# Where VectorE adds the last four chunks of exponentials in the last attention layer: behind the next unit's diagonal of maxima

## The chip, the core and the metric

The kernel runs on one core of a Trainium2 chip. The core has a matrix engine (TensorE, PE in the rows; its weight loads are the rows of PEld), VectorE (DVE), ScalarE (ACT), GpSimd (POOL) and a queue for transfers (SP). Each engine works through its own list of instructions in order and waits on semaphores for the others. [...]

The metric is the device time of one execution in microseconds (us), the median of several runs; less is better.

## The reference

Four layers, each a cross attention to the same context (8 batches of 1500 rows) and a feed-forward part, each added to `x`. The change lies in the attention of the last layer, 16 heads of 64 for 56 queries per batch:

```python
def _L3_xattn_ref(x, latents, ...):
    xn, latn = _layernorm(x, ln1_w, ln1_b), _layernorm(latents, ln2_w, ln2_b)
    q = latn @ Wq
    kv = jnp.concatenate([xn, latn], axis=1) @ Wkv
    k, v = jnp.split(kv, 2, axis=-1)
    ...
    weight = jnp.einsum('bhld,bhnd->bhln', q * scale, k * scale)
    weight = jax.nn.softmax(weight.astype(jnp.float32), axis=-1).astype(weight.dtype)
    out = jnp.einsum('bhln,bhnd->bhld', weight, v)
    return out.transpose(0, 2, 1, 3).reshape(b, l, INNER) @ Wo
x = x + _L3_xattn_ref(ctx_1024, _layernorm(x, axis=-1), ...)
x = x + _L3_ffn_ref(_layernorm(x, axis=-1), ...)
```

All arithmetic is in fp32.

## The kernel before

The last attention layer is cut into 16 **units**: half of the heads (8 heads x 56 queries = 448 columns) of one batch. The 1556 keys of a unit are 13 **chunks**: twelve of 125 keys and one of 56. A chunk's scores lie with the keys on the partitions, so the largest score of a query has to be found across chunks and then across partitions.

The work is ordered by hand, as **slots**. In slot u (functions `slot` of `unit_pe`, `unit_act`, `unit_dve`) the engines prepare the exponentials of unit u, make the scores of unit u+1 and weigh the values of unit u-1:

- TensorE multiplies keys by queries (L1021, `score`), two matmul records a chunk, into one of three PSUM banks in turn. ScalarE copies each bank to `SU`, a view of the buffer `ST` (L1689).
- VectorE takes the maximum over chunks into `ACC` as copies arrive (L2142, L2147, L2150, `chunk_max`) and folds the two halves together (L2155, `join_max`).
- TensorE waits for that at the next slot and turns the 448 columns of maxima in four transposes (L1036, `maxima_turn`, into PSUM bank `TR` 0). VectorE reduces them (L2169, `column_max`) and multiplies the result into a diagonal matrix `DG` (L2161, `diagonal`). TensorE, two chunks of scores further on, multiplies ones by `DG`, which spreads the maxima over all partitions (L1043, `maxima_spread`, bank `TR` 1).
- VectorE subtracts the spread maxima from the scores, in three pieces (L2177, `shift` 0, 1 and 2, the last with the 56-key chunk, L2181); ScalarE takes the exponentials of each piece (L1695, L1698, `exps`). Between pieces 1 and 2 VectorE writes the output of unit u-2 (L2189, a reciprocal, and L2192, `output`).
- The sum of the exponentials needs all 13 chunks added. GpSimd adds chunks 4 to 7 to chunks 0 to 3 into `EA`, a view of the buffer `mats` (L776), and then the 56-key chunk (L779). VectorE adds chunks 8 to 11 (L2234, semaphore `joined3`). TensorE sums the four columns of `EA` over the partitions one slot later (L1069, `sums`, which waits for `joined3`); ScalarE copies the sums out (L1713), and TensorE spreads them (L1076, `sums_spread`).
- TensorE weighs the values with the exponentials of unit u-1 in three parts (L1057, `weigh`). Every fourth slot, when two batches are complete, it also projects the output (L1085, `project`), which waits for VectorE's output of the same slot.

TensorE's list for one slot is: `weigh` part 0 (unit u-1), `maxima_turn` (u), scores 0 and 1 (u+1), `maxima_spread` (u), scores 2 and 3, `sums` (u-1), `sums_spread` (u-2), `weigh` part 1, scores 4 to 7, `project` in some slots, `weigh` part 2, scores 8 to 12. After unit 15 a drain slot finishes what is left.

Of the kernel before, what the change touches and what calls it, by code (L numbers as in the profile page):

```python
# [12 lines left out]
ALU = mybir.AluOpType  # L13
# [6 lines left out]
CH, CK = 12, 125  # L20
# [163 lines left out]
def megakernel(nc, A, scratch, normal, out):  # L184
    ctx = ExitStack()
    with ctx:
# [5 lines left out]
        def S(name):  # L192
            if name not in sems:
                sems[name] = ctx.enter_context(nc.semaphore(name))
            return sems[name]
# [72 lines left out]
        SU = ST[:, :, :].rearrange("p u (c n) -> p u c n", n=UNIT)  # L268
# [23 lines left out]
        EA = mats[0:CK, 0:4 * UNIT].rearrange("p (c n) -> p c n", c=4)  # L292
# [88 lines left out]
        def stand(eng, sem, value):  # L381


            eng.wait_ge(sem, value)
            eng.sem_inc(S("turns"), 1)
# [1573 lines left out]
        def _(dve):  # L1959
# [166 lines left out]
            def unit_dve():  # L2126
# [8 lines left out]
                def chunk_max(cnt, ring, c, vp, last):  # L2135

                    _, n = ring.next()
                    if c % 2 == 0 and c < CH or c == 1:
                        return
                    dve.wait_ge(used, n)  # L2140
                    if c == 3:
                        last[0] = cnt.mark(dve.tensor_tensor(ACC[0:CK, vp, :, :], SU[0:CK, vp, 0:2, :],  # L2142
                                                             SU[0:CK, vp, 2:4, :], ALU.max))
                        return
                    dve.wait_ge(chain, last[0])
                    if c == CH:
                        last[0] = cnt.mark(dve.tensor_tensor(ACC[0:NQ, vp, 0, :], ACC[0:NQ, vp, 0, :],  # L2147
                                                             SU[0:NQ, vp, CH, :], ALU.max))
                        return
                    last[0] = cnt.mark(dve.tensor_tensor(ACC[0:CK, vp, :, :], ACC[0:CK, vp, :, :],  # L2150
                                                         SU[0:CK, vp, c - 1:c + 1, :], ALU.max))

                def join_max(vp, last):
                    dve.wait_ge(chain, last[0])
                    dve.tensor_tensor(ACC[0:CK, vp, 0, :], ACC[0:CK, vp, 0, :], ACC[0:CK, vp, 1, :], ALU.max)\  # L2155
                       .then_inc(S("chunk_max3"), 1)

                def diagonal(values, name):


                    dve.tensor_tensor(DG[:, :, :],  # L2161
                                      ident[0:PAIR, 0:PAIR].rearrange("p (a n) -> p a n", a=1)
                                      .to_broadcast([PAIR, 4, PAIR]),
                                      values[:, :].rearrange("p (j a) -> p j a", a=1).to_broadcast([PAIR, 4, PAIR]),
                                      ALU.mult).then_inc(S(name), 1)

                def column_max(cnt, u):
                    dve.wait_ge(S("max_turned3"), u + 1)
                    dve.wait_ge(chain, cnt.mark(dve.tensor_reduce(  # L2169
                        rmx[:, :], TR[0:PAIR, 0, 0:4 * CK].rearrange("p (j k) -> p j k", j=4), X_AX, ALU.max)))  # L2170
                    diagonal(rmx, "diag_made3")

                def shift(u, up, p):
                    if p == 0:
                        dve.wait_ge(S("max_spread3"), u + 1)
                    w = SU[0:CK, up, 4 * p:4 * p + 4, :]
                    ins = dve.tensor_tensor(w, w, TR[0:CK, 1, 0:UNIT].rearrange("p (a n) -> p a n", a=1)  # L2177
                                            .to_broadcast([CK, 4, UNIT]), ALU.subtract)
                    if p == 2:
                        w = SU[0:NQ, up, CH, :]  # L2180
                        ins = dve.tensor_tensor(w, w, TR[0:NQ, 1, 0:UNIT], ALU.subtract)  # L2181
                    ins.then_inc(S("shifted3"), 1)

                def output(cnt, u, pair, half, up, whole=False):

                    o = (PO, PM)[up][:, 0:UNIT]
                    dve.wait_ge(S("sums_spread3"), u + 1)
                    stand(dve, S("y_ready3"), pair + PRIME)
                    dve.wait_ge(chain, cnt.mark(dve.reciprocal(RB, TR[:, 0, 0:UNIT])))  # L2189
                    if whole:  # L2190
                        dve.wait_ge(S("weighed3"), UNITS + WEIGHED)
                    dve.tensor_tensor(QB[:, 8 * up:8 * up + 8, half, 0:NQ], o.rearrange("p (h q) -> p h q", q=NQ),  # L2192
                                      RB.rearrange("p (h q) -> p h q", q=NQ), ALU.mult).then_inc(out_made, 1)

                def add(cnt, pair, bank=0):

                    dve.wait_ge(S("y_ready3"), pair + 1 + PRIME)
                    xb = X[:, bass.ds(pair, 1), :].rearrange("p a d -> p (a d)")
                    dve.tensor_tensor(xb, TR[0:ROWS, bank, 128:256], xb, ALU.add).then_inc(S("tail3"), 2)

                def slot(cnt, ring, i, s):
                    u, b = 4 * i + s, 2 * i + s // 2
                    first, last = isinstance(u, int) and u == 0, isinstance(u, int) and u == UNITS - 1
                    drain = isinstance(u, int) and u == UNITS
                    complete = s == 5
                    prep = not (isinstance(b, int) and b >= NB - 1)
                    running = {}

                    def maxima(c):
                        if not last:  # L2210
                            chunk_max(cnt, ring, c, (s + 1) % 2, running)

                    second = first or isinstance(u, int) and u == 1
                    if drain:
                        output(cnt, u - 2, i, 1, s % 2)
                        output(cnt, u - 1, i, 1, (s - 1) % 2, True)
                        add(cnt, i, 1)
                        return
                    column_max(cnt, u)
                    shift(u, s % 2, 0)  # L2220
                    shift(u, s % 2, 1)
                    if not second:
                        output(cnt, u - 2, i, (s - 2) // 2, s % 2)
                    shift(u, s % 2, 2)
                    for c in range(10):
                        maxima(c)
                    if complete:
                        add(cnt, i)
                    for c in range(10, chunks):
                        maxima(c)  # L2230
                    if not last:
                        join_max((s + 1) % 2, running)
                    stand(dve, S("added3"), u + 1)
                    dve.tensor_tensor(EA, EA, SU[0:CK, s % 2, 8:12, :], ALU.add).then_inc(S("joined3"), 1)  # L2234
                    if prep and s % 2 == 0:
                        ring.k += SKIPPED

# [2 lines left out]
                for c in range(chunks):  # L2240
                    chunk_max(cnt, ring, c, 0, running)
                join_max(0, running)
                slot(cnt, ring, 0, 0)
                slot(cnt, ring, 0, 1)
                base, n0, turn = n[0] + cnt.k, ahead(), per_turn()
                assert ring.k == n0
                for i in range(0, NB // 2 - 2):
                    cnt, ring = Count(i * MARKS + base), Ring(i * turn + n0, 0)
                    for s in range(2, 6):
                        slot(cnt, ring, i, s)  # L2250
                    assert cnt.k == MARKS, cnt.k
# [281 lines left out]
            dve.wait_ge(S("xn_ready"), 7)  # L2533
            ln_dve(7, XN, XN2)
            unit_dve()
            ln_dve(8, X, XN)
            dve.wait_ge(S("xn_ready"), 9)
# [29 lines left out]
```

## Time and profile before

| what | value |
|---|---|
| median of 3 runs | 1892.15 us (1891.13 to 1893.76) |
| the profiled execution | 1888.77 us |
| its span, first to last instruction | 1887.1 us |
| TensorE busy | 1706.1 us (90% of the span) |
| VectorE busy | 1392.4 us (74%) |
| ScalarE busy | 1032.0 us (55%) |
| GpSimd busy | 687.5 us (36%) |
| mean granted TensorE clock | 0.97 |

A row of the timeline gives when a group of like instructions starts, how long it runs, the engine, the line, what is written and read, and in brackets how long the engine was idle before it and what ended that. The end of a matmul is modelled, so gaps on TensorE are read from the starts of its weight loads. The last attention layer fills the span from about 1467 to 1878 us.

### The profile page before, as it was taken

Reading aid. Unit: us, or ns where it says so; the run is one execution under the profiler, and the core shown is the slowest. Engines: PE = TensorE matmul, PEld = TensorE weight load, DVE = VectorE, ACT = ScalarE, POOL = GpSimd, SP = SyncE. Lnnn points to the kernel's source line nnn. Section 1 sums busy time; section 2 is a strip of 40 time slices with the busy share of each in tenths; the row PEclk is TensorE's granted clock in tenths of the full one; section 3 lists DMA queues with packets and bytes.
Section 4 is the critical chain, followed back from the end, with each engine's and each line's share of the span. In section 5 each row is a group of like instructions: output and inputs, shape, how many; then the busy total and the mean of one; then the engine's idle time right before and its main releaser. Section 6 shows DMA issues by size and latency. Waiting matters only on the chain.

```text
span 1887.1 us, 31033 instructions
## 1 busy us (share of the span) xinstructions
PE 1706.1 (90%) x11584; PEld 991.3 (53%) x11584; DVE 1392.4 (74%) x2345; ACT 1032.0 (55%) x1518; POOL 687.5 (36%) x324
## 2 busy tenths in 40 slices
PE   4999999989999998698888889898889899999998
PEld 3666666646666666354444444454456444444443
DVE  3666666356555632899999999999964688787886
ACT  4556666556666652455555455555553655555552
POOL 3000031035244201476667666666711132222221
PEclk9999999999999998799999999999978999999999
DMA  3100125011111201001102021020110000000000
GB/s 109 50 34 34 40 76 127 18 50 64 69 50 55 79 18 53 22 11 62 63 9 72 1 71 61 12 72 1 55 60 23 1 33 33 33 33 22 31 13 5
DMA packets 24144, 81.47 MB, mean 43 GB/s; under 512 B 3717, under 2 KB 10935, under 8 KB 24001
## 3 DMA queue, kind: packets, MB, share of 16 engines
q1 hardware_dynamic: 20976, 71.94, 11.2%
q0 software_dynamic: 3024, 7.60, 1.5%
q8 instruction: 93, 1.52, 0.3%
q14 instruction: 51, 0.41, 0.1%
HBM read 60.86 MB, written 18.66 MB: 42 GB/s over the span
## 4 chain that ended last, share of the span: by engine, by line
PE 53%; DVE 21%; issue 13%; POOL 6%; ACT 5%; SPq 0%; DMA 0%; DVEq 0%; POOLq 0%; ACTq 0%
PE TR L905 9%; PE PS L889 7%; PE PS L1021 6%; DVE m L2283 5%; PE PO L923 4%; POOL ST L728 3%; PE PM L1057 3%; POOL ST L732 3%; PE PS L853 3%; DVE VV L2287 3%; DVE ACC L2287 2%; PE PO L1057 2%; DVE ST L2014 2%; PE TR L1467 2%; PE TR L817 2%
## 5 line engine op out<-in xcount | busy, mean ns | idle before, releaser
L728 POOL TENSOR_SCALAR ST<-ST,limit 128x1500 f32<-128x1500 f32 x54 | 219.5, 4065 | 201.9 <-DVE limit L2347 201.9
L817 PE MATMUL TR<-ones,ident 128*128 128x448 f32 x434 | 198.2, 588 | 39.3 <-DVE VV L2319 32.0
L905 PEld LDWEIGHTS TR<-ident,ST 112*125 112x125 f32 x1536 | 191.1, 188 | 60.7 <-issue 58.8
L905 PE MATMUL TR<-ident,ST 112*125 112x112 f32 x1536 | 220.2, 279 | 0.7 <-ACT ST L1610 0.7
L1610 ACT ACTIVATE ST<-TR 125x448 f32<-125x448 f32 x256 | 138.6, 542 | 149.2 <-PE TR L905 149.2
L1689 ACT ACTIVATE ST<-PS 125x448 f32<-125x448 f32 (+1 forms) x208 | 112.6, 543 | 165.7 <-PE PS L1021 161.5
L2283 DVE MAX8 m<-VV 128x8 f32<-128x750 f32 x224 | 203.0, 928 | 0.1
L1601 ACT ACTIVATE ST<-ST,least_r 112x1500 f32<-112x1500 f32 x128 | 196.7, 1537 | 5.9 <-DVE least_r L2014 5.8
L732 POOL TENSOR_TENSOR ST<-ST 128x1500 f32<-128x1500 f32 x54 | 181.7, 3365 | 15.1 <-POOL ST L728 14.8
L600 POOL TENSOR_TENSOR QP<-ACC,hm 128x672 f32<-128x672 f32 x15 | 19.6, 1306 | 445.9 <-PE PS L889 343.9
L1021 PE MATMUL PS<-QP,KTT 128*125 128x448 f32 (+1 forms) x416 | 173.0, 552 | 4.2 <-ACT ST L1689 3.4
L1245 PE MATMUL PS<-KTT,QP 128*128 128x500 f32 x336 | 161.3, 618 | 9.5 <-ACT ST L1809 9.5
L2014 DVE CUSTOM_DVE_ANT_0 ST<-PS,MM 112x1500 f32<-112x1500 f32 x64 | 110.1, 1721 | 63.9 <-PE PS L889 63.9
L2014 DVE CUSTOM_DVE_ANT_1 ST<-PS,none 112x1500 f32<-112x1500 f32 x64 | 110.1, 1721 | 63.8 <-PE PS L889 62.8
L776 POOL TENSOR_TENSOR mats<-ST 125x1792 f32<-125x1792 f32 x16 | 65.8, 4111 | 235.5 <-ACT ST L1695 235.5
L817 PEld LDWEIGHTS TR<-ones,ident 128*128 128x128 f32 x434 | 79.8, 198 | 131.0 <-issue 68.7
L1809 ACT ACTIVATE ST<-PS 128x1500 f32<-128x1500 f32 x56 | 79.5, 1420 | 123.6 <-DVE VV L2319 123.6
L889 PE MATMUL PS<-KTT,QP 32*112 32x500 f32 x768 | 140.9, 623 | 4.0 <-DVE least_r L2014 3.2
L2026 DVE COPY ST<-TR 125x448 f32<-125x448 f32 x128 | 79.8, 624 | 83.2 <-PE TR L905 82.3
L2287 DVE MATCH_REPLACE8 VV<-m,VV 128x750 f32<-128x750 f32 x140 | 129.0, 924 | 0.0
L923 PE MATMUL PO<-ST,VV 125*17 125x112 f32 x3072 | 123.3, 263 | 0.0
L1861 ACT ACTIVATE ST<-TR 125x512 f32<-125x512 f32 x168 | 94.5, 600 | 47.1 <-PE TR L1259 47.1
(349 smaller groups left out, 3123.0 us busy)
## 6 DMA issues: line engine op xcount, KB each, us to landing
NAT<-in_ctx SPq DMA_DIRECT2D x20, 750.0 KB
CT<-ctx_transposed SPq DMA_DIRECT2D x12, 750.0 KB, 10.8
ctx_transposed<-CT SPq DMA_DIRECT2D x8, 750.0 KB, 3.4
ctx_normal<-NAT SPq DMA_DIRECT2D x8, 750.0 KB
NAT<-ctx_normal SPq DMA_DIRECT2D x8, 750.0 KB
ctx_transposed<-QB SPq DMA_DIRECT2D x8, 750.0 KB, 9.7
KTT<-ctx_transposed SPq DMA_DIRECT2D x8, 750.0 KB, 4.2
VV<-ctx_normal SPq DMA_DIRECT2D x8, 750.0 KB
```

The lines of the kernel that those rows point to most:

```text
L728: pool.tensor_scalar(P[:, k % 2, :], SC[:, k % 2, :], limit[:, k % 2:k % 2 + 1], None, ALU.is_ge).then_inc(S("reached"), 1)
L732: pool.tensor_tensor(P[:, k % 2, :], P[:, k % 2, :], E[:, :], ALU.mult).then_inc(S("p_ready2"), 1)
L817: pe.matmul(o, ident[:, :], ones[:, 0:1].to_broadcast([128, T]), start=True, stop=True)
L889: mm = pe.matmul(PS[0:PAIR, n, 0:500], QP[rows_, par, at:at + PAIR], KTT[rows_, par, n * 500:(n + 1) * 500], start=True, stop=True)
L905: mm = pe.transpose(TR[0:CK, (k + r) % 2, m * PAIR:(m + 1) * PAIR], RP[0:PAIR, k % RING, c * CK:(c + 1) * CK], ident[0:PAIR, 0:PAIR])
L923: mm = pe.matmul(PO[QUAD * m:QUAD * m + VW, 0:PAIR], VP[0:CK, par, 4 * r + m, j, :], PR[0:CK, k % 2, 4 * r + m, :], start=(r == 0), stop=( ...
L1021: pe.matmul(o, KTT[:, par, c * CK:c * CK + size(c)], QP[:, par, half * UNIT:(half + 1) * UNIT], start=True, stop=True).then_inc(made, 1 + ...
L1245: mm = pe.matmul(PS[:, n, 0:500], QP[:, par, 128 * j:128 * j + 128], KTT[:, par, n * 500:(n + 1) * 500], start=True, stop=True)
L1601: act.activation(RP[0:PAIR, k % RING, :], RP[0:PAIR, k % RING, :], ACT.Exp, scale=-1.0, bias=least_r[:, k % RING:k % RING + 1]).then_inc(S ...
L2014: dve.tensor_tensor_reduce(out=RP[0:PAIR, k % RING, :].rearrange("p (n x) -> p n x", n=ROLLS), in0=PS[0:PAIR, 0:ROLLS, 0:500], in1=mask, s ...
L2283: return mark(dve.max(into[:, 8 * r:8 * r + 8], of))
L2287: return mark(dve.match_replace(out=of, in_to_replace=found[:, 8 * r:8 * r + 8], in_values=of, imm_value=LOWEST))
```

## The change

The add of chunks 8 to 11 (L2234 before, a new function `add_last` after) leaves the end of slot u. It stands in slot u+1 instead, behind `column_max`, which ends in the diagonal, and ahead of the three shifts. In the drain slot it stands first, where it stood in effect before.

```diff
+                def add_last(u, up):
+
+                    stand(dve, S("added3"), u + 1)
+                    dve.tensor_tensor(EA, EA, SU[0:CK, up, 8:12, :], ALU.add).then_inc(S("joined3"), 1)
+
...
                     if drain:
+                        add_last(u - 1, (s - 1) % 2)
                         output(cnt, u - 2, i, 1, s % 2)
                         output(cnt, u - 1, i, 1, (s - 1) % 2, True)
                         add(cnt, i, 1)
                         return
                     column_max(cnt, u)
+                    if not first:
+                        add_last(u - 1, (s - 1) % 2)
                     shift(u, s % 2, 0)
                     shift(u, s % 2, 1)
...
                     if not last:
                         join_max((s + 1) % 2, running)
-                    stand(dve, S("added3"), u + 1)
-                    dve.tensor_tensor(EA, EA, SU[0:CK, s % 2, 8:12, :], ALU.add).then_inc(S("joined3"), 1)
```

VectorE's list where one slot passes into the next, before (`mats<-mats,ST` is the add, `rmx<-TR` the reduction, `DG` the diagonal, `ST<-ST,TR` the shifts):

```order
L2147 TENSOR_TENSOR ACC<-ACC,ST 56x448
L2155 TENSOR_TENSOR ACC<-ACC 125x448
L2234 TENSOR_TENSOR mats<-mats,ST 125x1792
L2169 TENSOR_REDUCE rmx<-TR 112x4
L2161 TENSOR_TENSOR DG<-ident,rmx 112x448
L2177 TENSOR_TENSOR ST<-ST,TR 125x1792 x2
L2189 RECIPROCAL XNT<-TR 128x448
```

And the same place after:

```order
L2147 TENSOR_TENSOR ACC<-ACC,ST 56x448
L2155 TENSOR_TENSOR ACC<-ACC 125x448
L2169 TENSOR_REDUCE rmx<-TR 112x4
L2161 TENSOR_TENSOR DG<-ident,rmx 112x448
L2198 TENSOR_TENSOR mats<-mats,ST 125x1792
L2177 TENSOR_TENSOR ST<-ST,TR 125x1792 x2
L2189 RECIPROCAL XNT<-TR 128x448
```

The add has passed two instructions, the reduction and the diagonal, in each of slots 1 to 15; no other engine's list has changed. In the drain slot VectorE's list is the same before and after, with the add of unit 15 behind the last shift and ahead of the last two outputs:

```order
L2177 TENSOR_TENSOR ST<-ST,TR 125x1792
L2181 TENSOR_TENSOR ST<-ST,TR 56x448
L2198 TENSOR_TENSOR mats<-mats,ST 125x1792
L2189 RECIPROCAL XNT<-TR 128x448
L2192 TENSOR_TENSOR QB<-PO,XNT 128x8x56
```

There only the line number of the add is new.

## Rows read from the trace of the kernel before

**Rows 1.** Busy time of each engine over one plain slot: stretch, length, engines, clock, DMA

```profile
1577.92:1601.74 23.82, 23.52 (x69) 10.42 (x68) 19.66 (x16) 13.04 (x18) 6.09 (x3) 1.00 0.09 32
```

**Rows 2.** Waits from 1530 to 1850 us: in total, times, longest

```profile
PE TR L1043 <- DVE DG L2161: 4.0, 13, 0.5
```

**Rows 3.** Timeline from slot 7 into slot 8: start, length, engine, line, operation, idle before

```profile
1672.39 0.62 DVE L2155 TENSOR_TENSOR ACC<-ACC 125x448 f32<-125x448 f32 x1
...
1672.93 2.02 DVE L2234 TENSOR_TENSOR mats<-mats,ST 125x1792 f32<-125x1792 f32 x1
...
1673.86 0.59 PE L1036 MATMUL TR<-ident,ACC 125*112 125x125 f32 x4
...
1674.86 0.67 DVE L2169 TENSOR_REDUCE rmx<-TR 112x4 f32<-112x500 f32 x1
1675.04 0.19 PEld L1021 LDWEIGHTS PS<-QP,KTT 128*125 128x125 f32 x1 [0.19 <-issue]
...
1675.57 0.62 DVE L2161 TENSOR_TENSOR DG<-ident,rmx 112x448 f32<-112x448 f32 x1
1676.25 0.29 PEld L1043 LDWEIGHTS TR<-DG,ones 112*125 112x125 f32 x2 [1.02 <-DVE DG L2161]
...
1676.73 0.19 PEld L1021 LDWEIGHTS PS<-QP,KTT 128*125 128x125 f32 x1 [0.19 <-ACT ST L1689]
...
1677.30 3.95 DVE L2177 TENSOR_TENSOR ST<-ST,TR 125x1792 f32<-125x1792 f32 x2 [1.11 <-PE TR L1043]
...
1678.70 0.10 PEld L1069 LDWEIGHTS PS<-mats,ones 125*1 125x1 f32 x8 [0.65 <-issue]
```

**Rows 4.** Timeline of slot 0, where no add stands ahead of the reduction

```profile
1481.72 0.27 PE L1036 MATMUL TR<-ident,ACC 125*112 125x125 f32 x1
1482.03 0.68 DVE L2169 TENSOR_REDUCE rmx<-TR 112x4 f32<-112x500 f32 x1 [2.23 <-PE TR L1036]
...
1483.67 0.19 PEld L1021 LDWEIGHTS PS<-QP,KTT 128*125 128x125 f32 x1 [0.19 <-issue]
...
1484.81 0.18 PEld L1021 LDWEIGHTS PS<-QP,KTT 128*125 128x125 f32 x1 [0.19 <-issue]
```

**Rows 5.** Timeline where slots 1 and 2 begin, and of GpSimd in slot 1

```profile
1502.66 0.62 DVE L2155 TENSOR_TENSOR ACC<-ACC 125x448 f32<-125x448 f32 x1
...
1503.38 0.60 PE L1036 MATMUL TR<-ident,ACC 125*112 125x125 f32 x4
...
1505.14 0.67 DVE L2169 TENSOR_REDUCE rmx<-TR 112x4 f32<-112x500 f32 x1
...
1513.44 5.40 POOL L776 TENSOR_TENSOR mats<-ST 125x1792 f32<-125x1792 f32 x1 [14.88 <-ACT ST L1695]
...
1525.91 0.62 DVE L2155 TENSOR_TENSOR ACC<-ACC 125x448 f32<-125x448 f32 x1
...
1528.39 0.67 DVE L2169 TENSOR_REDUCE rmx<-TR 112x4 f32<-112x500 f32 x1
```

**Rows 6.** Chain that ended last, its pieces in slot 1: start, length, what

```profile
1515.23 4.57 DVE ACC L2150
1519.89 2.88 DVE ACC L2150
```

**Rows 7.** Timeline of slots 8 and 14: who has idle time in a plain slot

```profile
1683.16 3.99 POOL L776 TENSOR_TENSOR mats<-ST 125x1792 f32<-125x1792 f32 x1 [14.33 <-ACT ST L1695]
...
1834.35 0.54 ACT L1689 ACTIVATE ST<-PS 125x448 f32<-125x448 f32 x1 [1.40 <-PE PS L1021]
...
1842.83 1.09 DVE L2150 TENSOR_TENSOR ACC<-ACC,ST 125x896 f32<-125x896 f32 x1 [2.23 <-ACT ST L1689]
```

**Rows 8.** Timeline of slot 15 and the drain slot

```profile
1850.05 1.02 PE L1043 MATMUL TR<-DG,ones 112*125 112x448 f32 x2 [1.81 <-DVE DG L2161]
...
1851.10 3.95 DVE L2177 TENSOR_TENSOR ST<-ST,TR 125x1792 f32<-125x1792 f32 x2 [1.11 <-PE TR L1043]
...
1863.80 0.99 PE L1076 MATMUL TR<-SUB,pick 128*128 128x448 f32 x2 [0.76 <-ACT SUB L1713]
```

## The prediction

> **What bounds the kernel now.** I read the busy times over one slot first, then the waits of the stage, then the timeline where one slot passes into the next, then the first two slots and the end, which are unlike the rest. In a plain slot TensorE is busy for 23.52 of 23.82 us [rows 1]; what it waits for once in each of 13 slots is VectorE's diagonal [rows 2]. So TensorE's list sets the pace of this layer, but for one place, and the change touches that place.
>
> The timeline shows its size. In slot 8 the four transposes end at 1673.86 + 0.59 = 1674.45, but the reduction that reads them starts at 1674.86, because VectorE is busy with the add until then [rows 3]. In slot 0, where no add stands there, the transposes end at 1481.72 + 0.27 = 1481.99 and the reduction starts at 1482.03, 0.04 later [rows 4]. So the add holds the reduction back by 1674.86 - 1674.49 = 0.37 us; in slots 3 to 15 the same difference is 0.37 or 0.38, and I count 0.38.
>
> Whether TensorE feels that is read from its weight loads, since matmul ends are modelled. From the last load of score 1 to the first load of score 2, with the spread between them, it takes 1676.73 - 1675.04 = 1.69 us in slot 8 [rows 3] and 1484.81 - 1483.67 = 1.14 in slot 0, where the diagonal was early [rows 4]. So a slot loses 0.55 us there. That is more than 0.38: an earlier diagonal is worth its whole 0.38, and 0.17 of the wait is left.
>
> **The change part by part.** It adds and removes no work: fifteen adds of 2.02 us move past a reduction (0.67) and a diagonal (0.62) [rows 3]. The semaphore step in front of the add moves with it, no transfer is issued, and no other queue's order changes.
>
> *Taken away from in front of the reduction.* In slots 3 to 15, thirteen of them, the diagonal comes 0.38 earlier and TensorE's spread behind it: 13 x 0.38 = 4.94 us.
>
> *The first two slots.* In slot 1 the transposes end at 1503.38 + 0.60 = 1503.98 and the reduction starts at 1505.14, so the spread gains 1505.14 - 1504.02 = 1.12 [rows 5]. Slot 2 does not simply add to that, since there VectorE is late: its maxima were held up in slot 1 while GpSimd worked (4.57 and 2.88 us for instructions of 1.09) [rows 6, 7]. With the moved add VectorE's work in slot 1 comes only 0.37 earlier (1.12 less the 0.75 worked out below), so the folded maxima of slot 2, ready at 1525.91 + 0.62 = 1526.53, are ready at 1526.16, and TensorE then waits for them. From folded maxima to the end of the transposes takes such a waiting TensorE 1503.98 - 1503.28 = 0.70 (slot 1) [rows 5]. So the reduction of slot 2 starts at 1526.16 + 0.70 + 0.04 = 1526.90 and not at 1528.39: 1.49 us is gained in both slots together [rows 5]. Bounds: 0.76, if both behave as later slots do, and 1.86, if VectorE's work in slot 1 comes earlier by another 0.37.
>
> *Put in front of the shifts.* Neighbouring VectorE instructions overlap by 0.08 in the rows (the add runs to 1674.95, the next starts at 1674.86), so the add runs from 0.08 before the diagonal's end to 1.94 behind it, and the first shift starts 1.86 behind it. Before, the shift waited for the spread, 1677.30 - 1676.19 = 1.11 behind the diagonal [rows 3]. So against TensorE's own list the shifts, and all that VectorE does after them, come 0.75 us later. In slots 1 to 14 I cost this at nothing, by what hides it:
> - ScalarE's exponentials come 0.75 later. Behind the second of them stands the copy of chunk 4, which waits 1.40 us for TensorE's score [rows 7]; 0.65 is left.
> - VectorE's maxima of chunks 8 and 9 wait 2.23 us for copies [rows 7]; 1.48 is left, so the folded maxima, on which the next slot's transposes wait, come no later.
> - GpSimd's adds start behind the same exponentials and so keep their place beside VectorE's maxima.
> - The output that the projection waits for, in three slots and the drain, also comes 0.75 later. I found nothing waiting there in slots 5, 9 and 13 and count it as hidden.
> - The add itself, at its new place, runs while GpSimd is idle (14.33 us before its next add) [rows 7].
>
> If one of these covers is gone, the price is at most 0.75 a slot.
>
> *The new wait.* TensorE's sums of unit u-1 wait for the add, and behind them stands all of TensorE's list: the spreading of the sums, the values, the next scores. The sums' weight load stands 1678.70 - 1676.19 = 2.51 behind the diagonal [rows 3], the add ends 1.94 behind it: 0.57 to spare, so I take nothing. The other end is in the rivals. Below nothing it cannot go, since the sums stand behind two scores anyway.
>
> *Slot 15 and the end.* Here nothing hides the 0.75. No scores follow; TensorE waits 1.81 for the diagonal, the shifts start 1.1 behind the spread, and the exponentials end in the copy of the sums, for which TensorE waits 0.76 [rows 8]. The 0.38 of slot 15 is in the thirteen already; the shift behind it pays 0.75 on top. Bounds: nothing, and 1.13, if slot 15 does not gain its 0.38 either.
>
> Sum: 1.49 + 4.94 - 0.75 = 5.68 us, between 0.76 + 4.94 - 1.13 = 4.6 and 1.86 + 4.94 = 6.8. The profiled execution took 1888.77 us (a span of 1887.1 and 1.7 around it) and would take 1883.1; the median, 3.4 us above the profiled one, goes from 1892.15 to **1886.5**, 0.30% less.
>
> **The rivals.**
>
> *The sums wait.* The sums' weight load comes behind 0.65 us of "issue" [rows 3]. If that stretch begins only when the add's signal arrives, the load stands 1.94 + 0.04 + 0.65 = 2.63 behind the diagonal, 0.12 later than now, in 14 slots: 1.7 us back, 4.0 left, 1888.2 us. For it: the signals of the sums are waited for one after the other, just ahead of that load. Against it: 0.57 to spare is more than any wake in these rows (0.04 to 0.06).
>
> *Slower: VectorE and GpSimd collide.* The mechanism is in slot 1: VectorE's maxima of chunks 4 to 7 took 4.57 and 2.88 us in place of 1.09, while GpSimd's add of 5.40 us ran (3.99 elsewhere) [rows 5 to 7]. In later slots VectorE reaches these maxima as GpSimd's add ends, and the later shifts could spoil this. Price: 3.48 + 1.79 = 5.27 us a slot. To spare are 1.48 of idle time and the 0.74 by which folded maxima come early (1674.45 - 1673.01 = 1.44 before the transposes end, 0.70 needed) [rows 3, 5]. So it decides from 2.22 + 0.38 = 2.60 us of collision a slot; at the full price ten plain slots lose 2.67 each, and the time is about 1892 + 25 = 1917 us. Against it: GpSimd's add hangs on the exponentials behind shift 1, VectorE's maxima on the same shift, so both move by 0.75. The Trainium skill (SBUF — State Buffer, "Who interferes with whom") states the rule: a VectorE instruction with two SBUF inputs and a GpSimd instruction that reads SBUF exclude each other, and the second waits for the whole of the first. By that rule 4.57 us in slot 1 is a wait, and each slot in which GpSimd's add starts ahead of these maxima would repeat it; the slot 1 rows agree, and no later slot shows it.
>
> *Nothing.* The 0.38 is taken back in each slot by a wait that the trace of before does not show, the projection's or the scores' banks: 1892 us. Against it: TensorE has no other wait on VectorE in a plain slot. That the edit does not do what it says is excluded by VectorE's list, in which the add stands behind the diagonal.
>
> **How the numbers follow.** Forecast 0.72, sums wait 0.14, nothing 0.06, collision 0.08. The forecast's own range is 1892.15 - 6.8 = 1885.3 to 1892.15 - 4.6 = 1887.6. The three runs lie from 1.0 below to 1.6 above their median, so it becomes 1884.3 to 1889.2; the sums' wait at 1888.2 with some of that spread brings the upper end to 1889.4. Collision and nothing, 0.14, lie outside. A change of 0.2% (3.8 us, to 1888.4) is about what a measurement of this kernel can tell from none: the forecast lies beyond it but for 0.04 of its chance, the sums' wait by half. So faster 0.75, within 0.2% 0.17, slower 0.08.
>
> **What would show it right or wrong.** A plain slot of 23.45 us in place of 23.83, with the reduction 0.04 behind the transposes; 1.31 us from the last load of score 1 to the first of score 2; the first shift 1.8 to 1.9 behind the diagonal; TensorE's sums still 2.5 behind the diagonal (2.6 or more speaks for the first rival); the maxima of chunks 4 to 7 still 1.09 each (more speaks for the collision); VectorE's idle time ahead of chunk 9's maximum down from 2.23 to about 1.5; in the drain the copy of the sums 0.4 later behind the transposes of unit 15. The prediction is wrong if the slot stays at 23.8, or if a wait of TensorE on another line has grown.

## The result and the profile after

| | before | after |
|---|---|---|
| first comparison, median | 1892.39 us (1891.13 to 1893.76) | 1885.53 us (1882.95 to 1887.41) |
| ratio, 95% interval | | 0.9962 [0.995, 0.9975] |
| repeated comparison, median | 1891.18 us | 1887.48 us |
| ratio, 95% interval | | 0.9977 [0.9966, 0.9989] |
| profiled execution, span | 1888.77, 1887.1 us | 1885.04, 1883.3 us |

The kernel became faster, by 0.2 to 0.4%. The two intervals overlap from 0.9966 to 0.9975; the forecast of 5.7 us is 0.9970.

The waits of the kernel after from 1530 to 1845 us, over the plain slots (who waits for whom: in total, times, longest):

```profile
DVE ACC L2150 <- ACT ST L1689: 33.3, 23, 5.0
DVE rmx L2169 <- PE TR L1036: 18.9, 13, 1.5
PEld TR L1043 <- DVE DG L2161: 8.4, 13, 0.7
```

The row of TensorE's matmuls waiting for the diagonal [rows 2] is gone; only weight loads still wait, 0.65 in a plain slot, mostly under running matmuls. In its place VectorE waits for the transposes, 13 times: the reduction no longer comes too late. The same place as [rows 3], timeline from slot 7 into slot 8 after:

```profile
1670.96 0.63 DVE L2155 TENSOR_TENSOR ACC<-ACC 125x448 f32<-125x448 f32 x1
...
1672.35 0.59 PE L1036 MATMUL TR<-ident,ACC 125*112 125x125 f32 x4
...
1672.98 0.68 DVE L2169 TENSOR_REDUCE rmx<-TR 112x4 f32<-112x500 f32 x1 [1.39 <-PE TR L1036]
...
1673.54 0.19 PEld L1021 LDWEIGHTS PS<-QP,KTT 128*125 128x125 f32 x1 [0.19 <-issue]
1673.70 0.62 DVE L2161 TENSOR_TENSOR DG<-ident,rmx 112x448 f32<-112x448 f32 x1
...
1674.24 2.02 DVE L2198 TENSOR_TENSOR mats<-mats,ST 125x1792 f32<-125x1792 f32 x1
1674.37 0.29 PEld L1043 LDWEIGHTS TR<-DG,ones 112*125 112x125 f32 x2 [0.65 <-DVE DG L2161]
...
1674.85 0.19 PEld L1021 LDWEIGHTS PS<-QP,KTT 128*125 128x125 f32 x1 [0.19 <-issue]
...
1676.17 3.95 DVE L2177 TENSOR_TENSOR ST<-ST,TR 125x1792 f32<-125x1792 f32 x2
...
1676.83 0.10 PEld L1069 LDWEIGHTS PS<-mats,ones 125*1 125x1 f32 x8 [0.65 <-issue]
```

The transposes end at 1672.94, the reduction starts 0.04 later. From the last load of score 1 to the first of score 2 it takes 1674.85 - 1673.54 = 1.31 us (1.69 before). The diagonal ends at 1674.32; the shift starts 1.85 behind it (1.11 before), the sums' load 2.51 behind it, as before. A plain slot takes 23.46 us in place of 23.83.

What the forecast called cover is paid out as it said (timeline of slot 8 after, to be read against [rows 7]; the idle time is in the brackets):

```profile
1682.51 0.54 ACT L1689 ACTIVATE ST<-PS 125x448 f32<-125x448 f32 x1 [0.66 <-PE PS L1021]
...
1690.99 1.09 DVE L2150 TENSOR_TENSOR ACC<-ACC,ST 125x896 f32<-125x896 f32 x1 [1.49 <-ACT ST L1689]
```

ScalarE's room fell from 1.40 to 0.66, VectorE's from 2.23 to 1.49: 0.74 each, and a plain slot pays nothing for it.

**Where the time went, and what is not the change's.** Two profiled executions differ ahead of the changed layer too. An instruction of VectorE near the end of the first layer (L2442 before, L2448 after) started at 379.06 us before and 381.12 after; in all the runs of this study it started between 379.06 and 387.57, while from there to the reduction of unit 0 every one of them took 1102.4 to 1103.4 us. So the executions spread in the first 380 us, which the change does not touch. I therefore read each profile from the reduction of unit 0 to the end of the span:

| kernel | reduction of unit 0 | span | between | plain slot | from the reduction of unit 15 to the end |
|---|---|---|---|---|---|
| before | 1482.03 | 1887.1 | 405.1 | 23.83 | 38.4 |
| after | 1484.05 | 1883.3 | 399.3 | 23.46 | 39.1 |
| after, again | 1486.34 | 1885.6 | 399.3 | 23.46 | 39.1 |

The change is worth 5.8 us there. Ahead of it both profiles of the changed kernel are the later ones (1484.05 and 1486.34 against 1482.03), but the kernel before has one profile, whose time of 1888.77 us lies 2.4 us under the median of the repeated comparison, and its reduction of unit 0 is the earliest of all profiles here. That the change moves nothing ahead of its layer is argued from this and from the lists, which are the same there; it was not measured by itself.

### The profile page after: what moved, and what is told of

Same layout as the page of the kernel before. It is cut to its first block, busy times and chain, and to the rows that moved or that the text cites. A ratio compares the mean times of both kernels' runs of the same rounds, so it can differ in the third digit from the quotient of the medians.

```text
span 1883.3 us, 31033 instructions
## 1 busy us (share of the span) xinstructions
PE 1709.5 (91%) x11584; PEld 993.7 (53%) x11584; DVE 1393.7 (74%) x2345; ACT 1032.0 (55%) x1518; POOL 688.3 (37%) x324
## 4 chain that ended last, share of the span: by engine, by line
PE 59%; DVE 17%; issue 13%; POOL 6%; ACT 5%; SPq 0%; DMA 0%; DVEq 0%; POOLq 0%; ACTq 0%
PE TR L905 9%; PE PS L1021 9%; PE PS L889 7%; DVE m L2289 5%; PE PO L923 4%; PE PM L1057 4%; PE PO L1057 4%; POOL ST L728 3%; POOL ST L732 3%; PE PS L853 3%; DVE VV L2293 3%; DVE ACC L2293 2%; PE TR L1467 2%; DVE ST L2014 2%; PE TR L817 2%
```

## The experiments

**The changed kernel again,** with no edit, beside the experiments on TensorE's spread:

> The changed kernel once more, against the kernel before on the same chip, to narrow the interval. In the profiles the last attention layer, from the reduction of unit 0 to the end of the span, took 405.07 us before and 399.25 after, 5.82 less, while what lies ahead of it differed by 2 us between the two executions. My theory: only the 5.8 us belong to the change, so the ratio of the times is about 0.997, and the same stretch reads 399.3 again. If the change moved something ahead of that layer too, the ratio stays at 0.996 or below and the stretch ahead of unit 0's reduction differs again in the same direction.

Measured: 1887.48 us median against 1891.18 of the kernel before, ratio 0.9977 [0.9966, 0.9989]; from the reduction of unit 0 to the end 399.3 us once more, with the plain slot at 23.46. So the stretch of the changed layer repeats to a tenth of a microsecond, while the ratio of the medians moves by 0.15% from one comparison to the next.

**The add of unit 14 back ahead of the reduction, in slot 15 alone.**

```diff
+                    if last:
+                        add_last(u - 1, (s - 1) % 2)
                     column_max(cnt, u)
-                    if not first:
+                    if not first and not last:
                         add_last(u - 1, (s - 1) % 2)
```

> The changed kernel, but in slot 15 alone the add of unit 14 stands ahead of the reduction again, as before the change. My theory: slots 1 to 14 read as in the changed kernel (plain slot 23.46 us, first shift 1.85 behind the diagonal). In slot 15 the reduction starts 0.41 behind the transposes again in place of 0.04 (0.37 lost), and the first shift 1.11 behind the diagonal in place of 1.85 (0.74 won), so from the end of the transposes of unit 15 to the end of the span it takes 0.37 us less than in the changed kernel. The rival, that the end of the kernel hides the shifts' delay and TensorE's sums set it: it takes as long as in the changed kernel or 0.37 us longer.

Measured: slots 1 to 14 as after; in slot 15 the reduction starts 0.42 behind the transposes, the first shift 1.12 behind the diagonal, and from the reduction of unit 0 to the end it takes 398.8 us, 0.4 less than after. So in the last slot the old place is the better one: there the shifts' delay lies bare, and the forecast's term for the end has the right sign and size (0.38 lost ahead of the reduction, 0.75 won from there to the last matmuls, L1524). (The single time was 1884.76 us.)

**The add one place further back, behind the first shift.**

```diff
                     column_max(cnt, u)
+                    shift(u, s % 2, 0)
                     if not first:
                         add_last(u - 1, (s - 1) % 2)
-                    shift(u, s % 2, 0)
                     shift(u, s % 2, 1)
```

> The changed kernel with the add one place further back in slots 1 to 15, behind the first shift. My theory: the shift starts 1.11 behind the diagonal and the add runs from 3.05 to 5.06 behind it; TensorE's sums, which stand 2.51 behind the diagonal now, have to wait for it and come at about 5.10, so each of slots 1 to 14 becomes 2.6 us longer (a plain slot 26.05 us) and the end some 2.6 us: about 1885.5 + 39 = 1925 us. The rival (0.65 us of issue begins only when the add's signal arrives): sums at 5.75, a plain slot 26.7 us, about 1934 us. The rival that the place of the add does not matter as long as it is behind the diagonal: 23.46 us a slot.

Measured: 1953.89 us in one run, 62.5 more than the kernel before beside it. The sums' load stands 5.19 behind the diagonal, as the first theory had it but for the signal (the add ends 5.07 behind the diagonal, and the load follows 0.12 later and not 0.04), and not at 5.75; a slot whose clock stays up, slot 2, takes 26.16 us. But most take 27.7 to 29.2. Timeline of slot 4, and busy times of three stretches of it (stretch, length, TensorE, weight loads, VectorE, ScalarE, GpSimd, granted clock, DMA):

```profile
1594.60 0.93 PE L1069 MATMUL PS<-mats,ones 125*1 125x448 f32 x8 [2.64 <-DVE mats L2198]
1595.46 1.81 PE L1076 MATMUL TR<-SUB,pick 128*128 128x448 f32 x2
```

```profile
1592.00:1594.60 2.60, 0.00 (x0) 0.03 (x1) 2.60 (x3) 2.24 (x2) 0.00 (x0) 1.00 0.00 0
1594.60:1598.60 4.00, 4.00 (x13) 1.60 (x14) 2.94 (x2) 1.70 (x1) 0.31 (x1) 0.62 0.00 0
1598.60:1602.00 3.40, 3.40 (x10) 1.81 (x9) 3.37 (x3) 0.03 (x1) 3.40 (x1) 0.95 0.00 0
```

TensorE stood still for 2.64 us, and behind that its granted clock was 0.62 for 4 us (a mean of the two levels, 2.4 and 1.2 GHz): the two matmuls of the spreading of the sums took 1.81 us in place of 1.02. So a stall of TensorE can cost more than its own length here, and my estimate of 1925 us was short by that. The place of the add matters from both sides: ahead of the reduction it holds up the spread, behind a shift it holds up the sums.

**0.54 us more between the diagonal and the add.**

```diff
                     if not first:
+                        dve.tensor_tensor(IDLE[:, :, :], <ident as in diagonal>, <rmx as in diagonal>, ALU.mult)
                         add_last(u - 1, (s - 1) % 2)
```

> The changed kernel with one more VectorE instruction, of the diagonal's shape (0.62 us) and into a buffer that nobody reads, between the diagonal and the add in slots 1 to 15. It moves the add's end from 1.94 to about 2.48 behind the diagonal and the first shift from 1.85 to about 2.40. My theory (the sums wait for the signal alone, and the shifts' delay is hidden in slots 1 to 14): sums at 2.51 to 2.55, a plain slot 23.46 to 23.50 us, the end 0.54 us later: about 1 us more than the changed kernel. The rival of the issue time behind the signal: sums at 3.17, a plain slot 24.1 us, about 10 us more. If ScalarE's copy of chunk 4 has no room left (0.66 us idle ahead of it now), its idle time is gone, and a wait of TensorE for a bank appears at the scores.

Measured: the add ends 2.48 behind the diagonal, the sums' load stands 2.59 behind it, 0.11 later than the signal and 0.08 later than after; a plain slot takes 23.57 us. The rival of 0.65 us of issue behind the signal (3.17, 24.1 us) is excluded. The spare time of the sums is therefore 0.57 less 0.11, about 0.46 us. From unit 0's reduction to the end it takes 403.6 us, 4.3 more than after and not 1: 1.8 us of it come before the reduction of unit 15, and 2.5 at the end, where TensorE first waits 1.43 for the diagonal and then 1.54 for the add:

```profile
1852.52 1.67 PE L1070 MATMUL PS<-mats,ones 125*1 125x448 f32 x8 [1.54 <-DVE mats L2199]
```

```profile
1848.56:1851.96 3.40, 1.02 (x2) 0.29 (x2) 3.36 (x4) 0.00 (x0) 0.00 (x0) 0.89 0.00 0
1851.96:1855.06 3.10, 2.54 (x10) 0.67 (x11) 3.10 (x3) 0.73 (x1) 0.00 (x0) 0.50 0.00 0
```

Its clock is at the lower level right behind (0.50; the sums take 1.67 us in place of 0.93).

**GpSimd's add 0.9 us later.**

```diff
+                pool.tensor_copy(IDLE, <ident, seven times>)
                 pool.tensor_tensor(EA, SU[0:CK, up, 0:4, :], SU[0:CK, up, 4:8, :], ALU.add).then_inc(...)
```

> The changed kernel with one more GpSimd copy (128 x 896, about 0.93 us by a copy of that size) into a buffer that nobody reads, ahead of its add of chunks 4 to 7 in every slot. So this add starts and ends about 0.9 us later and VectorE's first maximum behind the shifts, which starts now as the add ends, meets it. My theory, with the collision as in slot 1: that first maximum takes about 1.9 to 2.0 us in place of 1.08 in each of slots 2 to 14, as it waits for the whole rest of GpSimd's add, and VectorE's idle time ahead of chunk 9's maximum (1.49 us) pays for it: a plain slot stays at 23.46 us, the time within 1 us of the changed kernel's. If the two engines only shared bandwidth, both would be stretched a little, neither by the whole overlap. If there is no collision outside slot 1, the maximum stays at 1.08.

Measured, timeline of slot 8 (lines are shifted by three in this kernel; L779 is GpSimd's add, L2145 VectorE's first maximum, L769 a copy):

```profile
1685.02 4.00 POOL L779 TENSOR_TENSOR mats<-ST 125x1792 f32<-125x1792 f32 x1
...
1688.12 1.85 DVE L2145 TENSOR_TENSOR ACC<-ST 125x896 f32<-125x896 f32 x1
...
1692.11 1.15 POOL L769 COPY VV<-LN_ 56x128 f32 x1
```

The maximum took 1.85 us (the median of 16) in place of 1.08, and ends 0.95 behind GpSimd's add: it waited for the whole rest of it. GpSimd's add itself kept its 4.00, and its small copy, 0.28 otherwise, took 1.15. That is the rule that the forecast took from the Trainium skill (SBUF — State Buffer, "Who interferes with whom"), and the row of the maximum agrees: the engine that starts second waits for the whole of the other's instruction. A plain slot still takes 23.46 us, so a collision of 0.77 us is paid by the cover of 1.49 us. The stretch to the end takes 401.2 us, 1.9 more than after, where I had expected less than 1: 0.9 in slots 0 and 1, and 1.0 at the end. The 1.0 is not GpSimd's. In the drain slot its add of the 56-key chunk starts 15.58 us behind the reduction of unit 15, as after (15.59), and VectorE's last add 16.86 behind it in both. But in slot 15 TensorE's granted clock fell (busy times as above, then the spreading of the sums, which takes 1.02 us after):

```profile
1849.67:1852.77 3.10, 3.08 (x11) 0.98 (x12) 3.10 (x2) 1.26 (x1) 0.00 (x0) 0.55 0.00 0
```

```profile
1851.09 1.86 PE L1079 MATMUL TR<-SUB,pick 128*128 128x448 f32 x2
```

So the slower rival's mechanism is real. It does not hold up VectorE in the plain slots of the changed kernel, where GpSimd's add ends as the first maximum starts, before and after, since both hang on the same shift; and 0.77 us of it would be covered. What a collision beyond the cover costs was not tried.

**TensorE's spread one chunk further back, after and before the change.**

```diff
                         scores(0)
                         scores(1)
-                        maxima_spread(u)
                         scores(2)
+                        maxima_spread(u)
                         scores(3)
```

In the kernel after:

> The changed kernel with TensorE's spread of the maxima one chunk of scores further back (behind score 2 in place of score 1). 0.17 us of waiting for the diagonal is left in each of slots 1 to 14 of the changed kernel (1.31 against 1.14 us). My theory: TensorE does not wait for the diagonal any more; the spread ends about 1.4 behind the diagonal, still ahead of the add's end, so the shifts start 1.85 behind the diagonal as now; a plain slot 23.29 us in place of 23.46, the layer 14 x 0.17 = 2.4 us less (396.9 us from unit 0's reduction to the end). The rival, that the later spread delays the shifts or a bank is not free: a plain slot of 23.46 us or more.

In the kernel before:

> The kernel before (the add ahead of the reduction) with TensorE's spread behind score 2: the wait is covered from the other side, by TensorE's order. My theory (a plain slot lost 0.55 us waiting for the diagonal, and nothing else): nearly all of the 0.55 goes, a plain slot 23.28 us in place of 23.83, 0.75 us in slots 1 and 2 together and 12 x 0.55 = 6.6 us in slots 3 to 14, 7.35 us less in all (397.7 us from unit 0's reduction to the end), more than the changed kernel gains, as the end pays nothing for it. The rival, that the gain of the change comes from the add's new place itself (less contention there, or an earlier maximum): this kernel stays near the kernel before, 23.8 us a slot.

Measured, in both, a plain slot of 23.27 us (in the second 23.17 to 23.37 from reduction to reduction, 23.27 in the mean) and 1.13 to 1.14 us for the loads around the spread where scores follow it, but for 1.68 and 1.53 in slots 1 and 2 of the second. In the kernel before the whole 0.55 of a plain slot went without moving the add: 398.0 us from unit 0's reduction to the end (397.7 expected), 1884.57 us median, ratio 0.9967 [0.9955, 0.9979]. Two reductions of VectorE in its timeline, three plain slots or 69.81 us apart:

```profile
1627.39 0.67 DVE L2169 TENSOR_REDUCE rmx<-TR 112x4 f32<-112x500 f32 x1
...
1697.20 0.67 DVE L2169 TENSOR_REDUCE rmx<-TR 112x4 f32<-112x500 f32 x1
```

So what the change wins in a plain slot is TensorE's wait for the diagonal and nothing else: taken away from the other side, the same wait gives the same and 0.17 to 0.19 a slot more, and once it is gone a plain slot takes 23.27 us wherever the add stands.

In the kernel after, the profile took 400.3 us from unit 0's reduction to the end in place of the 396.9 expected, in spite of the shorter slots (1887.0 us median, ratio 0.9977 [0.9967, 0.9986]). Up to unit 15's reduction 1.8 us are won; slot 0 gave back 0.76 of what I had counted, since there the diagonal had been early and the later spread only delayed the shifts. From there to the end it takes 42.0 us in place of 39.1. Busy times of slot 15 of this kernel, then the same two stretches of the kernel after:

```profile
1845.29:1848.69 3.40, 1.02 (x2) 0.31 (x3) 3.37 (x4) 0.00 (x0) 0.00 (x0) 0.92 0.00 0
1848.69:1851.79 3.10, 3.08 (x10) 0.96 (x11) 3.10 (x2) 1.26 (x1) 0.00 (x0) 0.50 0.00 0
```

```profile
1844.17:1847.57 3.40, 1.02 (x2) 0.30 (x3) 3.36 (x4) 0.00 (x0) 0.00 (x0) 1.00 0.00 0
1847.57:1850.67 3.10, 3.08 (x14) 1.37 (x15) 3.10 (x2) 1.26 (x1) 0.00 (x0) 1.00 0.00 0
```

The work and the waits are alike, 1.02 us of TensorE's work in 3.40; in one execution the clock was halved behind them, in the other not. Up to the last matmuls that cost 2.4 us; the other 0.5 lies in these, which took 2.06 us in place of 1.55. The mean granted clocks of all executions hint that this is not chance alone: nine of the twelve executions of this kernel have 0.965, as its profile has, and none of the sixteen of the kernel after lies under 0.967. It is a weak hint: the profile with the late GpSimd add has 0.969 in spite of its fall. Why two kernels with the same list in slot 15 should differ there is open.

**All three edits together, and two variants.** The changed kernel with the later spread and with slot 15's add at its old place:

> The changed kernel with the spread behind score 2 and with the add of unit 14 ahead of the reduction in slot 15 alone. My theory: the two savings add up, 2.4 + 0.4 us less than the changed kernel: 396.5 us from unit 0's reduction to the end, about 8.6 us (0.45%) less than the kernel before. The rival: without the waits of TensorE another wait appears in each slot (the folded maxima, the banks), and it stays near 399 us.

Measured: 397.7 us from unit 0's reduction to the end, 1.2 more than expected (slot 0 took 0.76 more and a fall of the clock to 0.60 in slot 15 cost 0.7, while the plain slots won 0.19 and not 0.17), 1884.06 us median, ratio 0.9961 [0.9948, 0.9975]. Then with slot 0's spread at its old place (the cut below is against the kernel after; the edit of slot 15 is as above):

```diff
+                        if not first:
+                            scores(2)
                         maxima_spread(u)
-                        scores(2)
+                        if first:
+                            scores(2)
                         scores(3)
```

> The three edits of the run before (add behind the diagonal in slots 1 to 14, spread behind score 2, add of unit 14 ahead of the reduction in slot 15), but with slot 0's spread behind score 1 as in the kernel before. In the two runs with the spread behind score 2 slot 0 took 22.75 us in place of 21.99, since nothing waits for a diagonal there and the shifts of unit 0 only came 0.75 later. My theory: slot 0 reads 21.99 again and the layer is 0.75 us shorter, 396.2 us from unit 0's reduction to the end if TensorE's clock stays at its upper level in slot 15, some 0.7 us more if it falls as in the run before; about 9 us less than the kernel before in a run. The rival: slot 1 gives it back, as VectorE is late there.

Measured: slot 0 at 21.99 us again, 396.7 us to the end, the clock of slot 15 at 1.00 in this profile. The 0.5 above the expected 396.2 lies behind the layer: the last matmuls start 33.83 us behind unit 15's reduction, as in the run with the old last slot (33.82), but take 1.98 us in place of 1.18. The times: 1884.97 us median, ratio 0.9962 [0.9949, 0.9975]. And, on top, TensorE's idle time of slot 15 filled with two chunks of the weighing:

```diff
+                        if last:
+                            part(1, None, (0, 1))
                         maxima_spread(u)
...
-                    part(1)
+                    part(1, None, (2, 3) if last else None)
```

> The same, with two of the four chunks of part 1 of the weighing of unit 14 moved ahead of the spread in slot 15, where TensorE has nothing to do for 1.8 us while it waits for the diagonal. My theory: the idle time ahead of the spread falls from 1.8 to about 0.3 us, the granted clock of slot 15 stays at 1.00 (it fell to 0.50 to 0.60 for some us in three of the profiles with this idle time or more), and the end takes as long as without a fall of the clock: 396.2 us from unit 0's reduction to the end. The rival, that the clock falls for another reason: it is at 0.5 to 0.6 there in spite of the filled time, or TensorE's moved work delays the spread and the shifts and the end grows by that.

Measured, slot 15 of this kernel (timeline, then busy times with the granted clock):

```profile
1843.83 1.02 PE L1043 MATMUL TR<-DG,ones 112*125 112x448 f32 x2 [0.29 <-DVE DG L2166]
```

```profile
1842.44:1845.84 3.40, 3.11 (x14) 0.80 (x13) 2.26 (x4) 0.00 (x0) 0.00 (x0) 1.00 0.00 0
```

The idle time is down from 1.80 to 0.29, the clock at 1.00, 396.8 us to the end: the moved work delays nothing, and nothing is won against the run before it (396.7), whose clock was up too. 1882.85 us median, ratio 0.9949 [0.9937, 0.9961], the lowest median of all kernels here, below the kernel before and below the changed one; its interval is clear of the changed kernel's second, and overlaps the first from 0.995 to 0.9961. That the filled time keeps the clock up is not shown by this, as the variant without it also had 1.00 in its one profile; nor do the two profiles show where the 2.1 us between the two medians come from.

## Why the prediction was right or wrong

The range of 1884.3 to 1889.4 about 1886.5 us held 1885.53 (and 1887.48 in the repeat), and the sum of 5.68 us stands against 5.82 in the stretch that the change touches. That the medians came within 1 us of the forecast is partly luck, as they lie 2 us apart for the same kernel; what bears the forecast out is the stretch, term by term:

- *The 0.38 in each of slots 3 to 15.* Right: 0.37, in all thirteen; 0.17 of the wait left, as worked out from the weight loads. The experiment in the kernel before shows that this wait is the whole effect in a plain slot.
- *The first two slots, 1.49.* Mis-sized: they gave 1.12 + 0.55 = 1.67. The step that failed is "the folded maxima of slot 2 ... are ready at 1526.16", that is, that VectorE's held-up maxima move by the 0.37 by which the shifts move. In slot 1 after, GpSimd and two of these maxima met in another order (timeline, VectorE's L2150 of chunks 4, 5 and of 6, 7, and GpSimd's L760):

```profile
1516.73 4.70 DVE L2150 TENSOR_TENSOR ACC<-ACC,ST 125x896 f32<-125x896 f32 x1
...
1521.54 1.83 DVE L2150 TENSOR_TENSOR ACC<-ACC,ST 125x896 f32<-125x896 f32 x1
...
1522.37 1.09 POOL L760 COPY KTT<-LT 128x56 f32 x1
```

  The same place on GpSimd in the kernel before:

```profile
1519.02 1.75 POOL L779 TENSOR_TENSOR mats<-mats,ST 56x448 f32<-56x448 f32 x1 [0.18 <-POOL mats L776]
1520.73 0.22 POOL L760 COPY KTT<-LT 128x56 f32 x1
1520.89 0.92 POOL L761 COPY QP<-big 128x896 f32 x1
```

  The maximum of chunks 6 and 7 took 1.83 us and not 2.88 [rows 6]. Before, it ended 0.96 behind GpSimd's second copy; after, it ended ahead of that copy, and the first copy took 1.09 us. The maxima of chunks 8 and 9 then came late in their turn, and the folded maxima came, against those of slot 1, 0.70 us earlier than before. The reduction gained only part of that: it starts 0.89 behind the folded maxima in slot 2, where the forecast had 0.74 as in slot 1.
- *The shifts 0.75 later, hidden in slots 1 to 14.* Right, in size (1.85 against 1.11 behind the diagonal) and in who pays: 0.74 of ScalarE's and VectorE's idle time.
- *The sums' wait.* Right that it costs nothing in slots 1 to 14 (2.51 behind the diagonal, unchanged). The spare time is 0.46, not 0.57, since TensorE's load follows the signal by 0.11; the rival of 0.12 a slot is excluded by the run with the pause.
- *The end, 0.75.* Right: the last matmuls (L1524) start 34.57 behind unit 15's reduction in place of 33.83, 0.74 later, and to the end of the span it takes 0.69 more. What I left out is that in slot 15 the sums do wait for the add: no scores stand ahead of them there, so the spare time worked out for slots 1 to 14 does not hold. A grown wait of TensorE on another line is one of the signs that the forecast itself gave for being wrong. Timeline of slots 15 and drain after, against [rows 8]:

```profile
1845.57 1.02 PE L1043 MATMUL TR<-DG,ones 112*125 112x448 f32 x2 [1.43 <-DVE DG L2161]
...
1847.60 0.93 PE L1069 MATMUL PS<-mats,ones 125*1 125x448 f32 x8 [1.01 <-DVE mats L2198]
...
1860.06 0.99 PE L1076 MATMUL TR<-SUB,pick 128*128 128x448 f32 x2 [0.41 <-ACT SUB L1713]
```

  That wait of 1.01 costs nothing by itself, since TensorE still waits 0.41 for ScalarE later. But with the 1.43 it leaves TensorE working 1.02 us out of 3.40. Of the six profiles with slot 15 in this form or with a longer second wait the clock fell right behind in four (the add behind the first shift, the pause, the late GpSimd add, the later spread in the kernel after) and stayed up in the two of the kernel after; of the five with one wait of 1.80 to 1.81 us, as before, it fell in one (all three edits). That is too few to say whether the change makes a fall likelier.
- *The rivals.* The collision is real where forced (1.85 for 1.08 us); without that it holds up VectorE's maxima in slots 0 and 1 alone. In the plain slots GpSimd's add of the 56-key chunk takes 1.86 to 1.93 us beside these maxima and 1.12 in the drain slot, before and after alike; in the waits of both profiles no engine waits for it there. "Nothing" is excluded by the slot of 23.46.
- *The median.* It fell by 6.9 us in the first comparison and 3.7 in the second, about the 5.8 that the profiles show. I put the rest down to the spread of the first 380 us, which the profiles show and which could not be read in the other executions.

## What to carry to other kernels

When the engine that sets the pace waits for a short chain on another engine, look at what stands in that engine's list ahead of the chain, and compute for each place both what it delays and when its own result is wanted: here the add had one place between two deadlines, with 0.46 us to spare. Ask also whether the waiting engine can do something else first, which here gave the same gain and more. Ends of loops need their own sum: the place that was right in fourteen slots was the wrong one in the last.

## What the runs showed of the hardware that I had not expected

- TensorE's granted clock fell in the middle of a busy layer: behind 2.64 us of standing still it was 0.62 over the next 4 us, and a slot that should have lost 2.7 us lost up to 5.7. With the same waits (1.43 and 1.01 us) it fell to 0.50 and 0.55 in two executions and stayed at 1.00 in two others; with one wait of 1.80 us it fell to 0.60 in one and stayed at 1.00 in another whose lists are the same from slot 1 on. What decides is open.
- A VectorE maximum that met a running GpSimd add waited for all of it (1.85 us, ending 0.95 behind it). Who comes next can turn out either way: in slot 1 the maximum of chunks 6 and 7 starts 0.87 us behind GpSimd's add of the 56-key chunk before and 0.88 after, yet before two GpSimd copies that start after it ran ahead of it (2.88 us), and after it ran ahead of them (1.83 us, and the first copy 1.09 in place of 0.22). What decides is open.
- The spread between executions of this kernel arises in its first 380 us (8.5 us from one profile to another); the 1100 us after that agreed within 1 us.
